# Products on single 32-wide heads become products on pairs of heads

## The chip, the cores and the metric

The program runs on one core of one Trainium2 chip. The metric is the time of one execution on the device in microseconds, lower is better. Before the change three executions took 3699.52, 3705.32 and 3710.18 us; the median is 3705.32 us.

## The reference

An RWKV-7 style attention layer is followed by an int8 feed-forward layer. The input is 2 sequences of 4096 tokens with 512 channels, in 16 heads of 32 channels. After layer norm, token shift and many projections each head runs a recurrence over time with a 32 x 32 state s:

```python
def step(s, inp):
    q_, w_, k_, v_, a_, b_ = inp
    sa = jnp.einsum('bhij,bhj->bhi', s, a_)
    s = s * w_[:, :, None, :] + sa[..., None] * b_[:, :, None, :] + v_[..., None] * k_[:, :, None, :]
    return (s, jnp.einsum('bhij,bhj->bhi', s, q_))
s0 = jnp.zeros((Bx, H, HS, HS), x.dtype)
_, y = jax.lax.scan(step, s0, (qt, wt, kt, vt, at, bt))
```

The output y is normalised per head, gated, projected by Wo, added to the input, normalised and quantised per token, and multiplied with the int8 weights:

```python
amax = jnp.max(jnp.abs(x2d), axis=-1, keepdims=True)
x_scale = jnp.maximum(amax, EPS) / 127.0
x_q = jnp.clip(jnp.round(x2d / x_scale), -128, 127).astype(jnp.int8)
acc = jax.lax.dot_general(x_q, weight_q, (((1,), (1,)), ((), ())), preferred_element_type=jnp.int32)
```

## The kernel before

The 4096 tokens are cut into 64 tiles of 64 tokens of both sequences, so 128 tokens a tile. Channels lie on the 128 partitions in 4 blocks, and a block holds 4 heads of 32 partitions, called quads. Within a tile the recurrence is solved in chunks of 32 tokens: one chunk of one block of one sequence is a group, and a tile has 16 groups, 8 for each of its two chunks.

For a group and head, the kernel makes score products of the removal keys bt and the keys kt with the decayed queries aq (`scores_b`, `scores_k`), masks them, and inverts a triangular 32 x 32 matrix by repeated squaring: `power` three times, `half_inverse`, `inverse`. Then for each of the two chunks c come value products (`from_values`), products with the old state (`from_state`), the solution (`solve_step`) and what it adds to outputs and state (`from_solutions`). All of these are fp32 products of 32 x 32 heads, each on the 32 rows and 32 columns of the array on which its head lies. Their results share two pairs of PSUM banks, `bank_a` and `bank_b`. The new state is the sum of a decayed old state `s_old`, made by GpSimd, and `s_new`, taken from PSUM by VectorE's transpose of 32 x 32 blocks; VectorE adds them in `update_state`.

The projections of 512 x 512 weights run on the whole array, in the banks `fb[0]` to `fb[3]`. The layer runs as a pipeline of tiles: one call of `tile_step(i)` mixes the inputs of tile i+1, projects tile i, solves the recurrence of tile i-1 and finishes tile i-2. Each engine has its own `tile_step`, a list of calls written out by hand. An engine takes its instructions strictly in that order and waits on counting semaphores; `count(m, n, k)` is the value that stands for the k-th of n signals of tile m. So the lists set the order of everything. There are no branches: the program of all 64 tiles is written out in full.

In the profile's lines, ScalarE's operations all stand in line 492, VectorE's two-operand ones in 705, GpSimd's products in 383. Several scratch tiles (pt, te, the old and new state and others) live in the space of the int32 weights and show as w_ffn_int. The single-head products are lines 1126 (scores), 1146 (powers), 1154 (half inverse), 1162 (inverse), 1173 (values), 1180 (state), 1189 (solve), 1199 (solutions); 1046 is the transpose of the normalised input xn, 1022 a projection, 1209 the one by Wo.

Of the kernel before, what the change touches and what calls it, by code (L numbers as in the profile page):

```python
# [34 lines left out]
def rwkv_ffn_kernel(nc, a, out):  # L35
# [11 lines left out]
    with ExitStack() as ctx:  # L47
# [36 lines left out]
        sig_floor = sb("sig_floor", [P, 1])  # L84

# [26 lines left out]
        aq = sb("aq", [P, G, 2, CHUNK])  # L112
# [7 lines left out]
        def in_spare(groups):  # L120
# [6 lines left out]
        plast = sb("plast", [P, G])  # L127
# [14 lines left out]
        u_sb = sb("u_sb", [P, GS, HS])  # L142
        state = [sb(f"state{n}", [P, GS, HS]) for n in range(2)]
        s_old = in_spare(GS)
        s_new = in_spare(GS)
# [45 lines left out]
         v_teT, v_t, v_rhs, v_snew, v_state, v_rkv) = (  # L191
            sem(f"v_{n}") for n in
            "pl vraw vsum vT qkT rk blT klT pm km e ptT sums te t4 tx teT t rhs snew state rkv".split())
        a_pw, a_u, a_y, a_g = (sem(f"a_{n}") for n in "pw u y g".split())
        g_qk, g_qkf, g_rkv, g_sold = (sem(f"g_{n}") for n in "qk qkf rkv sold".split())
# [59 lines left out]
        def quad(h):  # L255
            return slice(HS * h, HS * h + HS)

# [62 lines left out]
        def _(pool):  # L320
# [13 lines left out]
            def constants():  # L334
                pool.memset(w_hwa[:], 0.0).then_inc(zeroed, 1)
                pool.memset(w_hk[:], 0.0).then_inc(zeroed, 1)
                for t in (w_dec2, w_wa2, w_k2):
                    pool.memset(t[:], 0.0).then_inc(zeroed, 1)
                for t in (ident, ident_bf, one_wa, one_k):
                    then(pool.memset(t[:], 0.0))  # L340
# [16 lines left out]
            def masks():  # L357
# [3 lines left out]
                for h in range(QH):  # L361
# [14 lines left out]
                                        ident_half[:].unsqueeze(1).to_broadcast([P, G, HALF]),  # L376
                                        ALU.mult).then_inc(masks_done, 1)
# [19 lines left out]
            def kept_keys(i):  # L397
                pool.wait_ge(v_k, count(i, 1, 0))
                pool.wait_ge(a_ma, count(i, 1, 1))
                mul(kept[:], ga[:], gma[:]).then_inc(g_keep, 1)  # L400
# [46 lines left out]
            def tile_step(i, mix=True, project=True, solve=True, finish=True):  # L447
                j, m, n = i + 1, i - 1, i - 2
                if solve:
                    bonus(m)  # L450
                    weighted_bonus(m)
# [4 lines left out]
                if solve:  # L456
                    decayed_state(m, 0)
                if finish:
                    add_bonus(n)
                if solve:  # L460
                    bonus_values(m)
                if project:
                    undecayed(i)
                if finish:
                    norm2_rstd(n)
                    residual_bias(n)
                if solve:
                    decayed_state(m, 1)
# [21 lines left out]
        def _(act):  # L490
# [98 lines left out]

            def solution(m, c):  # L590
                act.wait_ge(p_u, count(m, NC, c + 1))
                run(u_sb[:], step_part(c, SOL), ACT.Copy).then_inc(a_u, 1)

            def outputs(m, c):

                act.wait_ge(v_snew, count(m, NC, c + 1))
# [34 lines left out]
            def tile_step(i, mix=True, project=True, solve=True, finish=True):  # L631
                j, m, n = i + 1, i - 1, i - 2
                if finish:
                    squared_heads(n)
                if project:
                    keys(i)
                    a_gate(i)
                    ma_gate(i)
                    squares(i)
                if solve:  # L640
# [6 lines left out]
                if solve:  # L647
                    power(m, 1)
                if project:
                    log_sigmoid(i)  # L650
                if finish:
                    head_affine(n)
                if project:
                    mk_gate(i)
                    values(i)
                if mix:
                    normalised(j)
                if project:
                    log_squares(i)
                if solve:  # L660
                    power(m, 2)
                if mix:
                    front_transposed(j)
                if project:
                    exponentials(i)
# [674 lines left out]
```

## Time and profile before

| what | value |
|---|---|
| median of three executions | 3705.32 us |
| the profiled execution | 3701.22 us, span 3698.3 us |
| mean granted clock of TensorE | 0.954 of full speed |
| TensorE matmul records | 104,641, busy 3098.7 us |
| VectorE busy | 2667.4 us |
| ScalarE busy | 1788.4 us, of it 655.6 in 511 table loads |
| GpSimd busy | 1282.1 us |

The span is the time from the first to the last instruction; busy time is the union of an engine's instructions. A matmul's end is modelled, so records of TensorE overlap and their means exceed their spacing: the busy time of a group over its count is the spacing. An fp32 product of the program is two records, each with a weight load of its own. Idle time in square brackets stands before the instruction of its row, with what released it.

### The profile page before, as it was taken

The numbers are of one execution on the slowest core, as the hardware profiler recorded it, in microseconds if no ns is written. First come the engines' busy times: TensorE is split into PE (matmuls) and PEld (weight loads), VectorE is DVE, ScalarE is ACT, GpSimd is POOL, SyncE is SP. The second block draws the span as 40 slices with busy tenths as digits, with TensorE's granted clock in tenths as the row PEclk, the third lists the DMA queues.
The fourth block names the chain that finished last, engine by engine and source line by source line (L and its number), as shares of the span: only waits on it lengthen the run. The fifth ranks groups of instructions, "written<-read, shape, count | busy, mean of one in ns | idle before, by whom it ended". The sixth has DMA issues, their size and how long they took to land.

```text
span 3698.3 us, 223242 instructions
## 1 busy us (share of the span) xinstructions
PE 3098.7 (84%) x104641; PEld 2719.9 (74%) x104704; DVE 2667.4 (72%) x5507; ACT 1788.4 (48%) x3071; POOL 1282.1 (35%) x1219
## 2 busy tenths in 40 slices
PE   6888788888888888888888888888888888888885
PEld 5777677777777777777777777777777777777774
DVE  4777777776777776777777777777777777777775
ACT  3454454553554544545545545455455454454451
POOL 3333333333333333333333333333333333333332
PEclk9999999999999999999999999999999999999997
DMA  3000000000000000000000000000000000000000
GB/s 105 14 15 18 15 21 18 16 21 15 18 18 18 19 18 15 21 19 15 21 16 18 18 18 18 18 15 21 18 15 18 18 18 18 15 21 18 15 15 17
DMA packets 39536, 73.05 MB, mean 20 GB/s; under 512 B 9812, under 2 KB 10836, under 8 KB 38616
## 3 DMA queue, kind: packets, MB, share of 16 engines
q1 hardware_dynamic: 38616, 58.77, 5.8%
q8 instruction: 823, 13.48, 1.5%
q14 instruction: 97, 0.79, 0.1%
HBM read 41.97 MB, written 16.78 MB: 16 GB/s over the span
## 4 chain that ended last, share of the span: by engine, by line
PE 63%; ACT 19%; issue 14%; DVE 2%; SPq 1%; DMA 0%; POOL 0%; POOLq 0%; ACTq 0%
PE bank L1022 15%; ACT L492 9%; PE bank L1209 7%; PE bank_a L1146 5%; PE bank_b L1126 4%; PE bank_a L1126 3%; PE bank_a L1173 3%; PE bank L1029 3%; ACT yc L492 3%; PE bank_b L1199 2%; PE bank_b L1173 2%; PE bank_a L1162 2%; PE bank_a L1154 2%; PE bank_a L1199 2%; PE bank L1065 2%
## 5 line engine op out<-in xcount | busy, mean ns | idle before, releaser
L492 ACT ACT_TABLE_LOAD x511 | 655.6, 1283 | 21.0 <-DVE shift L722 11.9
L383 POOL TENSOR_TENSOR w_ffn_int<-state,plast 128x256 f32<-128x256 f32 x128 | 94.3, 737 | 590.5 <-DVE plast L795 468.4
L492 ACT ACTIVATE pw<-bank_a 128x512 f32<-128x512 f32 x192 | 113.5, 591 | 335.8 <-PE bank_a L1146 335.3
L1209 PE MATMUL bank<-w_o,yc 128*128 128x512 f32 x512 | 260.0, 633 | 9.4 <-DVE yc L705 9.3
L1146 PE MATMUL bank_a<-pw,w_ffn_int 32*32 32x64 f32 x16384 | 258.6, 215 | 6.4 <-DVE pw L705 4.6
L1022 PE MATMUL bank<-xm_rg,w_r 128*128 128x128 f32 x2048 | 259.1, 281 | 0.6 <-issue 0.6
L1022 PE MATMUL bank<-xm_v,w_v 128*128 128x128 f32 x2048 | 255.8, 278 | 0.0
L1146 PEld LDWEIGHTS bank_a<-pw,w_ffn_int 32*32 32x32 f32 x16384 | 236.3, 105 | 23.5 <-DVE pw L705 5.0
L830 DVE STREAM_TRANSPOSE w_ffn_int<-bank_a 128x512 f32<-128x512 f32 x192 | 137.2, 714 | 156.9 <-ACT pw L492 155.5
L1146 PE MATMUL bank_a<-first,w_ffn_int 32*32 32x64 f32 x8192 | 142.0, 217 | 128.3 <-issue 128.3
L1022 PEld LDWEIGHTS bank<-xm_rg,w_r 128*128 128x128 f32 x2048 | 248.0, 198 | 1.7 <-issue 1.7
L1022 PE MATMUL bank<-xm_k,w_k 128*128 128x128 f32 x2048 | 241.4, 277 | 3.4 <-issue 3.4
L1022 PEld LDWEIGHTS bank<-xm_v,w_v 128*128 128x128 f32 x2048 | 238.6, 192 | 5.8
L1022 PEld LDWEIGHTS bank<-xm_k,w_k 128*128 128x128 f32 x2048 | 236.1, 194 | 3.7 <-issue 3.7
L1146 PEld LDWEIGHTS bank_a<-first,w_ffn_int 32*32 32x32 f32 x8192 | 124.0, 106 | 128.2 <-issue 128.2
L383 POOL TENSOR_TENSOR qkT<-qkT,faaaa_T 128x512 f32<-128x512 f32 x64 | 81.2, 1268 | 388.5 <-DVE qkT L871 388.5
L492 ACT ACTIVATE u_sb<-bank_a 128x256 f32<-128x256 f32 x64 | 24.6, 385 | 357.1 <-PE bank_a L1189 357.1
L1126 PE MATMUL bank_b<-aq,kt 32*32 32x64 f32 x8192 | 138.7, 215 | 63.2 <-issue 63.2
L705 DVE TENSOR_TENSOR first<-bank_a,mask_b 128x1024 f32<-128x1024 f32 x64 | 78.4, 1225 | 138.8 <-PE bank_a L1126 138.8
L1126 PEld LDWEIGHTS bank_b<-aq,kt 32*32 32x32 f32 x8192 | 119.4, 105 | 80.3 <-issue 73.7
L386 POOL TENSOR_TENSOR xm_wa<-xm_wa,xT 128x512 f32<-128x512 f32 x64 | 75.3, 1177 | 262.6 <-DVE xm_wa L740 262.6
L492 ACT ACTIVATE gate<-bank 128x512 f32<-128x512 f32 x64 | 38.3, 598 | 264.1 <-PE bank L1029 264.1
(197 smaller groups left out, 8166.8 us busy)
## 6 DMA issues: line engine op xcount, KB each, us to landing
xin<-in_x SPq DMA_DIRECT2D x128, 128.0 KB, 2.6
xres<-in_x SPq DMA_DIRECT2D x128, 128.0 KB, 2.8
out<-o_sb SPq DMA_DIRECT2D x128, 128.0 KB, 2.4
w_ffn_int<-in_weight_q SPq DMA_DIRECT2D x1, 2048.0 KB, 10.7
w_k<-in_Wk SPq DMA_DIRECT2D x1, 1024.0 KB
w_r<-in_Wr SPq DMA_DIRECT2D x1, 1024.0 KB
w_v<-in_Wv SPq DMA_DIRECT2D x1, 1024.0 KB
w_o<-in_Wo SPq DMA_DIRECT2D x1, 1024.0 KB, 13.4
```

The costliest lines, as they stand in the source:

```text
L383: return nc.gpsimd.tensor_tensor(out_, in0, in1, ALU.mult)
L386: return nc.gpsimd.tensor_tensor(out_, in0, in1, ALU.add)
L492: return nc.scalar.activation(out_, in_, func, **kw)
L705: return V.tensor_tensor(out_, in0, in1, op)
L830: V.transpose(pt, pairs(bank_a)[:, :, 0, :]).then_inc(v_ptT, 1)
L1022: ins = mm(bank[:, o * n:(o + 1) * n], weights[:, k, o * P:(o + 1) * P], x[:, k].rearrange("p b t -> p (b t)"), start=(k == 0), stop=(k == ...
L1029: ins = mm(bank[:, o * TOK:(o + 1) * TOK], weights[:, o * P:(o + 1) * P], hidden[:], start=True, stop=True)
L1126: ins = mm(bank[q, 64 * n:64 * n + 64], keys_[q, g, :], aq[q, g].rearrange("p j t -> p (j t)"), start=True, stop=True)
L1146: ins = mm(bank_a[q, 64 * n:64 * n + 64], pt[q, g, :], source[q, g, 0:2].rearrange("p j t -> p (j t)"), start=True, stop=True)
L1173: mm(bank[q, 4 * CHUNK * j:4 * CHUNK * j + 3 * CHUNK], vT[q, g, :], km[q, g].rearrange("p j t -> p (j t)"), start=(j % 4 == 0), stop=False ...
L1199: ins = mm(bank[q, 4 * CHUNK * j + CHUNK:4 * CHUNK * j + 3 * CHUNK], u_sb[q, j, :], first[q, g, 2:4].rearrange("p j t -> p (j t)"), start= ...
L1209: ins = mm(fb[0][:], yc[:, k * TOK:(k + 1) * TOK], w_o[:, k, :], start=(k == 0), stop=(k == KB - 1))
```

## The change

Pairs of heads are put on 64 rows and 64 columns of the array. For that the operand that stays in the array must be block-diagonal: ScalarE writes it twice, once scaled by a vector that is 1 on the even heads and 0 on the odd, once with the opposite. This is done for bt and kt (score products), for the values vT and for the solutions u. The decayed state is made in the same form by scaling with plast, which now carries the parity. The query tile aq gets a third part, an identity, so that the state product also writes the decayed old state into the place of the new one in PSUM; the addition on VectorE goes, and `update_state` only transposes. The decayed state of the second chunk is made by VectorE instead of GpSimd. Powers, half inverse, inverse and solve stay as they were. The lists of all four engines are rearranged, and an explicit load of a table with both logarithm and exponential stands ahead of the exponentials.

```diff
+        parity = sb("parity", [P, 2])
...
-        aq = sb("aq", [P, G, 2, CHUNK])
+        aq = sb("aq", [P, G, 3, CHUNK])
...
+        bt2, kt2 = (in_spare(2 * G).rearrange("p (g h) t -> p g h t", h=2) for _ in range(2))
...
+                nc.gpsimd.tensor_tensor(aq[:, :, 2, :], ident32[:].unsqueeze(1).to_broadcast([P, G, HS]),
+                                        ident32[:].unsqueeze(1).to_broadcast([P, G, HS]),
                                         ALU.mult).then_inc(masks_done, 1)
...
-            def decayed_state(m, c):
-                if c == 0:
-                    pool.wait_ge(v_pl, count(m, 1, 1))
-                pool.wait_ge(v_state, count(m, NC, c + 1))
-                pl = plast[:].rearrange("p (g c) -> p g c", c=NC)[:, :, c:c + 1].to_broadcast([P, GS, HS])
-                mul(s_old, state[c][:], pl).then_inc(g_sold, 1)
+            def decayed_state(m):
+                pool.wait_ge(v_pl, count(m, 1, 1))
+                pool.wait_ge(v_state, count(m, NC, 1))
+                pl = plast[:].rearrange("p (g c) h -> p g c h", c=NC)[:, :, 0, :].unsqueeze(3).to_broadcast(
+                    [P, GS, 2, HS])
+                mul(s_old2[:], state[0][:].unsqueeze(2).to_broadcast([P, GS, 2, HS]), pl).then_inc(sold, 1)
...
+            def by_parity(out_, in_):
+                run(out_[:, :, 0, :], in_, ACT.Identity, scale=parity[:, 0:1])
+                return run(out_[:, :, 1, :], in_, ACT.Identity, scale=parity[:, 1:2])
+
             def solution(m, c):
                 act.wait_ge(p_u, count(m, NC, c + 1))
-                run(u_sb[:], step_part(c, SOL), ACT.Copy).then_inc(a_u, 1)
+                by_parity(u2, step_part(c, SOL)).then_inc(a_u, 1)
+
+            def removal_pairs(m):
+                act.wait_ge(v_b, count(m, 1, 1))
+                act.wait_ge(p_sb, count(m, 1, 0))
+                by_parity(bt2, bt[:]).then_inc(a_b2, 1)
...
+            def exp_tables():
+                nc.scalar.preload_act_table_set("natural_log_exp_and_others")
...
             def update_state(m, c):
                 dve.wait_ge(p_s, count(m, NC, c + 1))
-                V.transpose(s_new, step_part(c, NEW)).then_inc(v_snew, 1)
-                dve.wait_ge(v_snew, count(m, NC, c + 1))
-                dve.wait_ge(g_sold, count(m, NC, c + 1))
-                tt(state[(c + 1) % 2][:], s_new, s_old, ALU.add).then_inc(v_state, 1)
+                V.transpose(state[(c + 1) % 2][:], step_part(c, NEW)).then_inc(v_state, 1)
+
+            def decayed_state(m):
+                dve.wait_ge(v_state, count(m, NC, 2))
+                pl = plast[:].rearrange("p (g c) h -> p g c h", c=NC)[:, :, 1, :].unsqueeze(3).to_broadcast(
+                    [P, GS, 2, HS])
+                tt(s_old2[:], state[1][:].unsqueeze(2).to_broadcast([P, GS, 2, HS]), pl, ALU.mult).then_inc(sold, 1)
...
             def scores(bank, keys_):
-                for n, g, q in ALL:
-                    ins = mm(bank[q, 64 * n:64 * n + 64], keys_[q, g, :],
-                             aq[q, g].rearrange("p j t -> p (j t)"), start=True, stop=True)
+                for n, g, q in head_pairs([(g, g) for g in range(G)]):
+                    ins = mm(bank[q, 64 * n:64 * n + 64], both(keys_[q, g]),
+                             both(aq[q, g, 0:2]), start=True, stop=True)
...
-                for j, g, q in step_systems(c):
-                    ins = mm(bank[q, 4 * CHUNK * j:4 * CHUNK * j + 2 * CHUNK], s_old[q, j, :],
+                for j, g, q in step_pairs(c):
+                    ins = mm(bank[q, 4 * CHUNK * j:4 * CHUNK * j + 3 * CHUNK], both(s_old2[q, j]),
                              aq[q, g].rearrange("p j t -> p (j t)"), start=False, stop=False, skip_group_check=True)
...
                 if solve:
                     scores_b(m)
+                    scores_k(m)
                 if project:
                     gates(i)
                 if solve:
-                    scores_k(m)
                     power(m, 0)
```

What the engines' lists say now is best seen in three places. The first is TensorE, from the third power (source pw, result in bank_a) on. Before, the value products (km, vT) stand directly ahead of the half inverse (L1154), and the state product (L1180) ahead of the inverse (L1162):

```order
L1146 MATMUL bank_a<-pw,w_ffn_int 32x64 x64
L1046 MATMUL bank<-ident,xn 128x128 x4
L1209 MATMUL bank<-w_o,yc 128x512 x2
L1173 MATMUL bank_b<-km,vT 32x96 x32
L1154 MATMUL bank_a<-pw,w_ffn_int 32x32 x64
L1209 MATMUL bank<-w_o,yc 128x512 x2
L1022 MATMUL bank<-mix,w_maa 128x128 x4
L1180 MATMUL bank_b<-aq,w_ffn_int 32x64 x32
L1162 MATMUL bank_a<-pw,w_ffn_int 32x16 x64
```

After the change (L1209 is the power, L1237 values, L1217 half inverse, L1225 inverse, L1244 state, L1273 the projection by Wo):

```order
L1209 MATMUL bank_a<-pw,w_ffn_int 32x64 x64
L1237 MATMUL bank_b<-km,vT 64x96 x16
L1104 MATMUL bank<-ident,xn 128x128 x4
L1070 MATMUL bank<-xm_rg,w_r 128x128 x4
L1273 MATMUL bank<-w_o,yc 128x512
L1217 MATMUL bank_a<-pw,w_ffn_int 32x32 x64
L1273 MATMUL bank<-w_o,yc 128x512 x2
L1070 MATMUL bank<-mix,w_maa 128x128 x4
L1225 MATMUL bank_a<-pw,w_ffn_int 32x16 x64
L1273 MATMUL bank<-w_o,yc 128x512
L1244 MATMUL bank_b<-aq,s_old 64x96 x16
```

The value products stand ahead of the transposes of xn, with a block of queries behind them, and the state product comes behind the inverse.

The second is ScalarE, from the second power's copy (pw) on. Before:

```order
L492 ACTIVATE pw<-bank_a 128x16x32
L492 ACT_TABLE_LOAD
L492 ACTIVATE lnsig<-sig,sig_floor 128x512
L492 ACTIVATE yc<-yc,ln_b,ln_w 128x128 x4
L492 ACT_TABLE_LOAD
L492 ACTIVATE gmk<-bank 128x512
L492 ACTIVATE val<-bank 128x512
L492 ACTIVATE xn<-xin,shift,rs 128x512
```

After:

```order
L504 ACTIVATE pw<-bank_a 128x16x32
L504 ACTIVATE yc<-yc,ln_b,ln_w 128x128 x4
L504 ACTIVATE vT<-vT,parity 128x16x32 x2
L504 ACT_TABLE_LOAD
L504 ACTIVATE lnsig<-sig,sig_floor 128x512
L504 ACTIVATE xn<-xin,shift,rs 128x512
L504 ACTIVATE pw<-bank_a 128x16x32
L504 ACTIVATE val<-bank 128x512
```

The pairs of values (vT, twice) have come in; mk's gate gmk with its table load is gone from here, and the third power's copy and val stand behind xn.

The third is VectorE, around the first mixed input xm_wa. Before:

```order
L909 TENSOR_SCALAR x2n<-xres,mv,rs 128x512
L911 TENSOR_REDUCE qs<-x2n 128x1
L913 TENSOR_SCALAR qs<-qs 128x1
L915 RECIPROCAL qs<-qs 128x1
L919 TENSOR_SCALAR x2n<-x2n,qs 128x512
L921 TENSOR_SCALAR q_bf<-x2n 128x512
L740 SCALAR_TENSOR_TENSOR xm_wa<-bank,maa,xx 128x128 x4
L856 STREAM_TRANSPOSE rhs_sb<-bank_a 128x256
L740 SCALAR_TENSOR_TENSOR xm_k<-bank,maa,xx 128x128 x4
```

After:

```order
L900 STREAM_TRANSPOSE state<-bank_b 128x256
L744 TENSOR_TENSOR s_old<-state,plast 128x512
L779 SCALAR_TENSOR_TENSOR xm_wa<-bank,maa,xx 128x128 x4
L952 TENSOR_SCALAR x2n<-xres,mv,rs 128x512
L954 TENSOR_REDUCE qs<-x2n 128x1
L956 TENSOR_SCALAR qs<-qs 128x1
L958 RECIPROCAL qs<-qs 128x1
L896 STREAM_TRANSPOSE rhs_sb<-bank_a 128x256
L962 TENSOR_SCALAR x2n<-x2n,qs 128x512
L964 TENSOR_SCALAR q_bf<-x2n 128x512
L779 SCALAR_TENSOR_TENSOR xm_k<-bank,maa,xx 128x128 x4
```

The quantiser (x2n, qs, q_bf) stood ahead of xm_wa and now stands behind it, cut by the second right-hand side rhs_sb.

## Rows read from the trace of the kernel before

**Rows 1.** The page: busy engines and chain; a window: engines' busy us, granted clock, DMA.

```profile
PE 3098.7 (84%) x104641; PEld 2719.9 (74%) x104704; DVE 2667.4 (72%) x5507; ACT 1788.4 (48%) x3071; POOL 1282.1 (35%) x1219
...
PE 63%; ACT 19%; issue 14%; DVE 2%; SPq 1%; DMA 0%; POOL 0%; POOLq 0%; ACTq 0%
...
100.00:3600.00 3500.00, 2977.49 (x101195) 2619.24 (x101252) 2569.40 (x5305) 1728.77 (x2968) 1223.17 (x1111) 0.96 0.07 18
```

**Rows 2.** The waits of TensorE: us in total, times, longest us.

```profile
PE bank_a L1146 <- issue: 129.8, 76, 2.5
PE bank L1046 <- ACT xn L492: 78.4, 63, 14.3
PE bank_a L1162 <- issue: 67.7, 39, 2.4
PE bank_b L1126 <- issue: 63.2, 64, 1.8
PE bank_a L1154 <- issue: 47.6, 36, 2.3
PE bank_b L1199 <- ACT u_sb L492: 37.2, 64, 0.6
PE bank_b L1189 <- issue: 32.3, 31, 1.5
PE bank_a L1199 <- issue: 22.6, 26, 1.5
```

**Rows 3.** The timeline of TensorE: start, us, group, [idle before].

```profile
1809.85 1.10 PE L1180 MATMUL bank_a<-aq,w_ffn_int 32*32 32x64 f32 x64
...
1824.23 0.42 PE L1126 MATMUL bank_b<-aq,kt 32*32 32x64 f32 x16
1825.46 1.77 PE L1126 MATMUL bank_b<-aq,kt 32*32 32x64 f32 x112 [0.80 <-issue]
1827.05 0.40 PE L1146 MATMUL bank_a<-first,w_ffn_int 32*32 32x64 f32 x15
1829.63 1.77 PE L1146 MATMUL bank_a<-first,w_ffn_int 32*32 32x64 f32 x113 [2.19 <-issue]
...
1835.11 2.06 PE L1146 MATMUL bank_a<-pw,w_ffn_int 32*32 32x64 f32 x128
...
1851.43 0.25 PE L1154 MATMUL bank_a<-pw,w_ffn_int 32*32 32x32 f32 x5 [1.71 <-issue]
```

**Rows 4.** The page's DMA queues: packets, MB, share of 16 engines.

```profile
q8 instruction: 823, 13.48, 1.5%
```

**Rows 5.** A window of 2 us: busy us by engine, PEclk, DMA.

```profile
1806.00:1808.00 2.00, 2.00 (x45) 1.77 (x48) 1.83 (x6) 0.28 (x1) 0.52 (x1) 0.50 0.04 12
```

**Rows 6.** Groups of instructions, TensorE: busy us, mean ns, idle before.

```profile
L1022 PE MATMUL bank<-xm_rg,w_r 128*128 128x128 f32 x2048 | 259.1, 281 | 0.6 <-issue 0.6
...
L1146 PE MATMUL bank_a<-pw,w_ffn_int 32*32 32x64 f32 x16384 | 258.6, 215 | 6.4 <-DVE pw L705 4.6 <-issue 1.5
...
L1173 PE MATMUL bank_b<-km,vT 32*32 32x96 f32 x4096 | 97.8, 242 | 0.8 <-DVE km L810 0.4 <-issue 0.4
```

**Rows 7.** Groups of instructions, ScalarE.

```profile
L492 ACT ACT_TABLE_LOAD x511 | 655.6, 1283 | 21.0 <-DVE shift L722 11.9
...
L492 ACT ACTIVATE xn<-xin,shift,rs 128x512 f32<-128x512 f32 x64 | 52.2, 815 | 0.0
...
L492 ACT ACTIVATE u_sb<-bank_b 128x256 f32<-128x256 f32 x64 | 24.6, 385 | 54.3 <-PE bank_b L1189 53.6
```

**Rows 8.** The timeline of ScalarE, first power's copy to xn.

```profile
1831.47 0.60 ACT L492 ACTIVATE pw<-bank_a 128x512 f32<-128x512 f32 x1 [4.79 <-PE bank_a L1146]
...
1843.98 0.82 ACT L492 ACTIVATE xn<-xin,shift,rs 128x512 f32<-128x512 f32 x1
```

**Rows 9.** The timeline of VectorE, first mixed input to the decayed queries.

```profile
1809.99 1.13 DVE L740 SCALAR_TENSOR_TENSOR xm_wa<-bank,maa,xx 128x128 f32<-128x128 f32 x4 [1.86 <-PE bank L1065]
...
1817.54 0.68 DVE L705 TENSOR_TENSOR aq<-r_raw,pdec 128x512 f32<-128x512 f32 x1
```

More of the change, by code:

```diff
@@ L338, in constants @@
                     pool.memset(t[:], 0.0).then_inc(zeroed, 1)
+                then(pool.memset(parity[:], 1.0))
+                for h in range(QH):
+                    q = quad(h)
+                    then(pool.memset(parity[q, 1 - h % 2:2 - h % 2], 0.0))
                 for t in (ident, ident_bf, one_wa, one_k):
@@ L632, in tile_step @@
                 j, m, n = i + 1, i - 1, i - 2
+                if solve:
+                    removal_pairs(m)
+                    key_pairs(m)
+                if project:
+                    keys(i)
                 if finish:
@@ L648, in tile_step @@
                     power(m, 1)
+                if finish:
+                    head_affine(n)
+                if solve:
+                    value_pairs(m)
                 if project:
                     log_sigmoid(i)
[L651 to L655, printed above, removed]
                 if mix:
                     normalised(j)
-                if project:
-                    log_squares(i)
                 if solve:
                     power(m, 2)
+                if project:
+                    values(i)
                 if mix:
@@ L957, in tile_step @@
                 if project:
+                    decay_sums(i)
+                if solve:
+                    bonus_rows(m)
+                    power(m, 2)
+                if project:
                     key_decay(i)
-                if solve:
-                    bonus_sums(m)
-                    token_major_keys(m)
-                    power(m, 2)
                 if mix:
@@ L966, in tile_step @@
                     half_inverse(m)
+                    inverse(m)
                 if project:
@@ L970, in tile_step @@
                     right_hand_sides(m, 0)
-                    inverse(m)
+                    bonus_sums(m)
                 if finish:
@@ L1036, in _, with head_pairs, step_pairs, both @@
             ALL = systems([(g, g) for g in range(G)])
+            def head_pairs(groups):
+                return [(n, g, two_heads(h)) for n, g in groups for h in range(QH // 2)]
             def step_systems(c):
                 return systems([(j, j * NC + c) for j in range(GS)])
+            def step_pairs(c):
+                return head_pairs([(j, j * NC + c) for j in range(GS)])
+            def both(t):
+                return t.rearrange("p h t -> p (h t)")
             def transposed_input(i):
@@ L1073, in hidden, with keys @@
                 full(fb[(3, 2)[n]], w, x, [0]).then_inc(p_hid, 1)
-            def keys(i):
-                pe.wait_ge(g_xm, count(i, 4, XK + 1))
-                pe.wait_ge(v_xm, count(i, 4, XRG + 1))
-                full(fb[0], w_k, xm[XK], range(KB)).then_inc(p_k, 1)
+            def keys(i, blocks):
+                if blocks[0] == 0:
+                    pe.wait_ge(g_xm, count(i, 4, XK + 1))
+                    pe.wait_ge(v_xm, count(i, 4, XRG + 1))
+                ins = full(fb[0], w_k, xm[XK], blocks)
+                if blocks[-1] == KB - 1:
+                    ins.then_inc(p_k, 1)
             def gates(i):
@@ L1167, in from_values @@
                 if c == 0:
+                    pe.wait_ge(a_vT2, count(m, 1, 1))
                     pe.wait_ge(v_klT, count(m, 1, 1))
@@ L1261, in tile_step @@
                 if solve:
+                    inverse(m)
+                if finish:
+                    project_out(n, [3])
+                if solve:
                     from_state(m, 0)
-                    inverse(m)
                     output_gate(m)
                     solve_step(m, 0)
-                    from_solutions(m, 0)
                 if project:
```

140 lines of the change are left out of this document (82 added, 58 removed).

## The prediction

> **What bounds the kernel now.** I read the busy shares first [rows 1], then the chain of waits, then the list of who waited for whom on TensorE, and last one tile in the timeline. The reader is to see in the first that no engine is full: TensorE 84%, VectorE 72%, ScalarE 48%. The chain says 63% TensorE, 19% ScalarE and 14% "issue", which is time in which an engine waits for nothing that the profile shows. There are 104,641 matmul records for 64 tiles, 1635 a tile, since each fp32 product of the code is two records. Between 100 and 3600 us 101,195 of them ran [rows 1], so a steady tile takes 3500 x 1635 / 101,195 = 56.6 us. All terms below are for one such tile.
>
> TensorE stands still for two reasons [rows 2]. The larger is "issue" ahead of or inside the products on single heads: 129.8 + 67.7 + 63.2 + 47.6 + 32.3 + 22.6 = 363 us, 5.7 us a tile. The other is the transposed input waiting for ScalarE's xn: 78.4 us, 1.2 us a tile.
>
> The timeline shows what the "issue" gaps are [rows 3]. The group of 128 records at 1824.23 breaks after 16 of them for 0.80 us; the next group breaks after 15 for 2.19 us. From one restart (1825.46) to the break are 112 + 15 = 127 records. Each record has a weight load of its own, so that is 254 instructions. From the restart at 1829.63 to that at 1851.43 are 636 records, five times 127. Instructions arrive on their own DMA queue in 823 packets of 13.48 MB, 16.4 KB each [rows 4]; 104,641 records with their loads, over 823 packets, are 254 to a packet. I conclude that TensorE eats its program in blocks of 256 and halts when the next is late. From restart to restart with the shortest work between them pass 1829.63 - 1825.46 = 4.2 us, so I take 4 us as the time in which a block comes: whoever spends less than 4 us on 128 records waits for the rest. 128 full products of 128 columns take about 16 us and never wait; 128 single-head records take 2.0 us (the group at 1835.11 [rows 3]) and can wait 2 us. The Trainium skill ("Runtime: NRT & Kernel Launch", Instruction fetch mechanics) has the same blocks of 256 instructions, and says that crossing into a new one costs little and is mostly hidden. The trace disagrees on the cost; by that rule the change would earn nothing here, which is the third rival.
>
> After two gaps within the 3 us before 1804 the granted clock falls to 0.50 of 2.4 GHz, the lower level of 1.2 GHz [rows 5]. Over the steady part it is 0.96 [rows 1], so 8% of the time is at half rate, and costs up to 4% of 56.6 = 2.3 us a tile.
>
> **The change part by part.**
>
> *Fewer, larger products.* Scores take 32 products instead of 64, twice; value, state and solution products 16 instead of 32, twice each. That is 160 products, 320 records and 640 instructions fewer of 3270 a tile. What one of the new records costs no row shows. The nearest rows [rows 6]: 64 columns on 32x32 come every 258.6/16384 = 15.8 ns, four of them side by side, so 63 ns on each quarter; 96 columns come every 97.8/4096 = 23.9 ns, 95 ns on a quarter; 128 columns on the whole array every 259.1/2048 = 126 ns. So a column costs about 1 ns in the part of the array that it streams over, and parts run side by side. Two 64-row tiles side by side give one record of 64 columns every 31 ns: half as many records, twice the spacing, the same time (2.0 us for a score group). Lower end of the unknown: 15.8 ns, as now per record, which would save 1.0 us on each score group and 6 us a tile in all. Upper end: the two tiles do not overlap, 63 ns (second rival). I take 31 ns, since it follows the price of a column that all three rows share. By this the busy time of these products does not change at all.
>
> The Trainium skill ("TensorEngine Tiling (Array Packing)", Key Properties) says that a change of tiling mode drains TensorE. The power group at 1835.11 stands between 128x128 groups; it takes 2.06 us, 16.1 ns a record against 15.8 on the mean, with no idle ahead [rows 3]. As I count the order, the mode changes 22 times a tile before and 24 times after. By rule and row alike that term is under 0.2 us.
>
> *State carried by identity columns.* The state product streams 96 columns instead of 64: the time of the value products, 64 x 23.9 ns = 1.5 us [rows 6], instead of 1.1 (at 1809.85 [rows 3]); twice, so about +0.9, and 1.0 with its part of the rest. VectorE loses two additions of 256 elements and gains one product of 512; GpSimd loses one product of two. VectorE's 2667.4/64 = 41.7 us a tile [rows 1] stay as they are.
>
> *Late instruction blocks.* Scores to first power were 128 + 32 + 128 + 128 = 416 records in 7.1 us. Now they are 64 + 64 + 32 + 128 = 288 in the same 7.1 us. The scores alone, 128 records in 4.0 us, no longer wait; only gates and first power (160 records in 3.1 us) do. A block that lies wholly in there wants 4 us and has 2.0 to 2.6, and only some positions of the block border do this: I average 1.0 us. In the second half, half-inverse and inverse (128 records each, denser than the powers) keep 12 large records of 2 us between them; the 128 records of value products ahead are 32 in the same 1.5 us, and the state, solve and solution part has 340 records in 11.6 us, above 4 us a block. I average 0.7 us there and 0.8 us for the two later powers and the solves. 5.7 - 2.5 = 3.2 us saved. Bounds: nothing saved (rival three), all 5.7 saved (rival four).
>
> *ScalarE.* It makes block-diagonal pairs: six copies of 512 elements with a scale per partition, and one more of 256 for each solution. The nearest row with such a scale is xn, 815 ns; a plain copy of 256 is 385 [rows 7]. That is 6 x 0.77 to 6 x 0.815 = 4.6 to 4.9 us, plus 0.8. Against it stands one table load of 1283 ns less: 511 loads now, 447 in the order of the new program, 7 a tile instead of 8. ScalarE goes from 28 to about 32.5 us of the tile and stays far from full; what counts is where. The pairs of bt and kt run while TensorE does the key products (32 records of 126 ns, 4.0 us). The pairs of values run ahead of xn, but a load, mk's gate and val leave that stretch: from the first power's copy to xn's end it is 13.3 us now (1831.47 to 1844.80 [rows 8]). The two copies I take at 0.6 us each (0.77 at most, twice the row of 256): 13.3 - 1.28 - 1.2 + 1.6 = 12.4 after. TensorE meanwhile gets 1.5 us of value products ahead of the transposes. So the wait for xn goes: -1.2 us. What is late next is the third power's copy, which now stands behind xn; I find it 0.6 us ahead of need. The solutions: the first had no cover and waited (37.2 us in all, 0.6 a tile [rows 2]); it now has gate_hidden's 1.0 us. The second loses its cover of 1.1 us for the short transposes of the quantised rows, 0.4 us, and needs 0.8 us of ScalarE: +0.7. With 0.7 us for the inverse, which meets VectorE's half-inverse pieces sooner, and for the pairs of keys, new waits cost 0.8 us net.
>
> *VectorE's turn of the tile.* The quantiser's four pieces move behind the first mixed input. From that group to the end of aq took 8.2 us (1809.99 to 1818.22 [rows 9]); it now holds the quantiser and a transpose more, some 3.5 us, and is about 12 us. TensorE has 13 us from there to the scores. It fits by about 1 us; if it does not, that is rival one.
>
> *Clock.* With half of the gaps gone I give back 1.0 of the 2.3 us.
>
> Sum: -3.2 + 1.0 - 1.2 + 0.8 - 1.0 = -3.6 us, 53.0 us a tile. Of the 64 tiles some 62 count in full, as filling and draining tiles lack parts: -223 us. The profiled execution took 3701.2 us with a span of 3698.3; the median of the runs is 3705.3, 0.1% more, which I leave out. 3701 - 223 = 3478, rounded to 3475 us.
>
> **The rivals.**
> 1. VectorE or ScalarE becomes the bound at the turn of the tile, or at the third power: about 2 us of new wait a tile. For it speaks that both margins above are under 1 us and VectorE is busy 41.7 of 53. 55.0 us a tile, 3600 us.
> 2. The 64x64 products do not run side by side: scores +2.0 us twice, value and state +1.5 four times, solutions +1.0 twice, +12 us. Less the 5.7 us of gaps, which such slow records would hide, and the clock and xn: about 61.5 us a tile, 4000 us, slower. It decides from the point where a 64-column record comes every 42 ns instead of 31 (3.6 us / 320 records). Against it: every narrower shape in the trace overlaps its row groups.
> 3. Instruction blocks do not set the gaps, and they and the clock stay: 1.0 - 1.2 + 0.8 = +0.6 us, 3740 us, slower by 1%. Against it: the breaks stand 254 to 256 instructions apart.
> 4. The gaps all go, and with them the clock's dips: another 3.2 us less, or the same sum by records faster than 31 ns. 49.5 us a tile, 3260 us.
>
> **How the numbers follow.** Forecast 0.50, its own range 3400 to 3550; rival one 0.20, rival two 0.05, rival three 0.05, rival four 0.17; the last 0.03 is for no change, within 0.3%, which is what a measurement can tell. Faster holds forecast, rivals one and four: 0.87. Slower 0.10. The range reaches down to near rival four and up past rival one: 3280 to 3640.
>
> **What would show it.** Right: 1315 matmul records a tile; 64-column records on 64x64 about 31 ns apart, the score group 2.0 us; "issue" ahead of single-head products under 3 us a tile, still 256 instructions apart; hardly a wait for xn; granted clock near 0.98; ScalarE about 2080 us busy, VectorE near 2670. Wrong: a score group of 1 or of 4 us; gaps as long with fewer instructions; new waits of TensorE for the pairs or for VectorE's aq over 1 us a tile.

## The result, and the profile after

The changed kernel takes 3240.39 us, the median of 8 executions (3237.14 to 3248.53), against 3710.26 us of the kernel before beside it. The ratio is 0.8738, with a 95% interval of 0.8725 to 0.875: 12.6% faster, or 470 us. The forecast was 3475 us with a range down to 3280, so the time lies below the range; even the fourth rival, 3260 us, was not low enough.

From the page of the changed kernel: busy time by engine, granted clock in 40 slices, the queue that brings instructions, and the chain.

```profile
span 3242.8 us, 182672 instructions
...
PE 3024.3 (93%) x84161; PEld 2675.1 (82%) x84224; DVE 2625.6 (81%) x5443; ACT 1974.0 (61%) x3519; POOL 1270.1 (39%) x1161
...
PEclk9999999999999999999999999999999999999998
...
q8 instruction: 664, 10.88, 1.4%
...
PE 92%; issue 3%; ACT 2%; DVE 2%; POOL 0%; POOLq 0%; ACTq 0%; DVEq 0%
```

The reader is to see that TensorE is now busy 93% of the span instead of 84%, and carries 92% of the chain instead of 63%. There are 84,161 records, 1315 a tile as forecast. The instruction queue brings 664 packets instead of 823 [rows 4], in the ratio of TensorE's instructions. "Issue" in the chain has gone from 14% to 3% [rows 1].

The steady part, and two groups of products in their new form (columns as in the groups ahead of the prediction):

```profile
100.00:3100.00 3000.00, 2852.07 (x79890) 2527.52 (x79949) 2482.48 (x5156) 1875.11 (x3343) 1187.95 (x1031) 1.00 0.07 19
```

```profile
L1187 PE MATMUL bank_b<-aq,w_ffn_int 64*64 64x64 f32 x4096 | 130.1, 218 | 0.0
L1244 PE MATMUL bank_b<-aq,s_old 64*64 64x96 f32 x2048 | 105.1, 251 | 4.0 <-issue 3.2
...
L1237 PE MATMUL bank_b<-km,vT 64*64 64x96 f32 x2048 | 102.4, 247 | 2.5 <-issue 2.5
```

A steady tile takes 3000 x 1315 / 79,890 = 49.4 us, where it took 56.6. The granted clock is 1.00 where it was 0.96 [rows 1]. The 64-column records on 64x64 come every 130.1/4096 = 31.8 ns, twice the 15.8 ns of single heads [rows 6], so the products themselves became no cheaper. The value products take 50 ns a record, against 23.9 for half the work.

The waits of TensorE, the counterpart of [rows 2]:

```profile
PE bank_a L1253 <- DVE rhs_sb L896: 41.2, 64, 0.6
PE bank_a L1209 <- issue: 35.7, 43, 1.7
PE bank_a L1263 <- ACT u L504: 35.0, 64, 0.9
PE bank L1104 <- ACT xn L504: 14.6, 1, 14.6
```

All of TensorE's waits for "issue" add up to 80 us, where all of them (the six groups of [rows 2] and smaller ones) made 425 before. xn is waited for once, at the start, instead of 63 times. The second solution and its right-hand side are now the longest repeated waits for data. Two of the three "issue" gaps in one tile of the timeline:

```profile
1799.79 1.74 PE L1209 MATMUL bank_a<-pw,w_ffn_int 32*32 32x64 f32 x110
1803.00 0.41 PE L1209 MATMUL bank_a<-pw,w_ffn_int 32*32 32x64 f32 x10 [1.47 <-issue]
...
1840.15 2.08 PE L1187 MATMUL bank_a<-aq,w_ffn_int 64*64 64x64 f32 x64
1842.07 2.03 PE L1187 MATMUL bank_b<-aq,w_ffn_int 64*64 64x64 f32 x64
...
1847.39 0.66 PE L1209 MATMUL bank_a<-first,w_ffn_int 32*32 32x64 f32 x33 [0.72 <-issue]
```

A score group is 2.0 us, as before, with half the records. The gap of 0.72 us stands where two gaps of 0.80 and 2.19 us stood [rows 3]. From the restart at 1803.00 to the next one, at 1826.03 (0.50 us, among the rows left out), are 635 records, five times 127: the distance in instructions is the old one.

**Where the 455 us between the two spans are.** Idle time of TensorE fell from 3698.3 - 3098.7 = 600 us to 218: "issue" -345, xn -64, all other waits +26 (87 to 113). Its busy time fell by 74 us, although the state products took 54 us more, so the rest of its work ran 128 us shorter. The clock can account for that: at a mean granted clock of 0.954 up to 0.046 x 3698 = 170 us are lost, at 0.992 up to 0.008 x 3243 = 26 us. This is an estimate and not a clean split, as the busy time of single groups also moved with their neighbours (the xm_rg products went from 259 to 285 us).

### The profile page after: what moved, and what is told of

It is laid out like the page before. It is cut to its first block, busy times and chain, and to the rows that moved or that the text cites. A ratio compares the mean times of both kernels' runs of the same rounds, so it can differ in the third digit from the quotient of the medians.

```text
span 3242.8 us, 182672 instructions
## 1 busy us (share of the span) xinstructions
PE 3024.3 (93%) x84161; PEld 2675.1 (82%) x84224; DVE 2625.6 (81%) x5443; ACT 1974.0 (61%) x3519; POOL 1270.1 (39%) x1161
## 4 chain that ended last, share of the span: by engine, by line
PE 92%; issue 3%; ACT 2%; DVE 2%; POOL 0%; POOLq 0%; ACTq 0%; DVEq 0%
PE bank L1070 30%; PE bank_a L1209 12%; PE bank L1273 8%; PE bank L1077 4%; PE bank_a L1187 4%; PE bank_b L1187 4%; PE bank_b L1244 3%; PE bank_b L1237 3%; PE bank_a L1237 3%; PE bank_a L1244 3%; PE bank_a L1217 2%; PE bank_a L1225 2%; PE bank L1123 2%; PE bank_a L1263 2%; PE bank_b L1263 2%
## 5 line engine op out<-in xcount | busy, mean ns | idle before, releaser
L504 ACT ACTIVATE u<-bank_a,parity 128x256 f32<-128x256 f32 x128 | 53.6, 470 | 386.7 <-PE bank_a L1253 386.7
L1070 PE MATMUL bank<-xm_rg,w_r 128*128 128x128 f32 x2048 | 285.3, 282 | 3.1 <-issue 2.3
L1209 PE MATMUL bank_a<-pw,w_ffn_int 32*32 32x64 f32 x16384 | 263.9, 216 | 21.8 <-issue 17.0
L1273 PE MATMUL bank<-w_o,yc 128*128 128x512 f32 x512 | 268.5, 625 | 12.1 <-DVE yc L744 9.3
L1209 PEld LDWEIGHTS bank_a<-pw,w_ffn_int 32*32 32x32 f32 x16384 | 239.6, 106 | 41.0 <-issue 20.7
L1070 PEld LDWEIGHTS bank<-xm_rg,w_r 128*128 128x128 f32 x2048 | 248.9, 191 | 27.3 <-issue 16.4
L504 ACT ACTIVATE u<-bank_b,parity 128x256 f32<-128x256 f32 x128 | 53.7, 470 | 341.8 <-PE bank_b L1253 341.8
L399 POOL TENSOR_TENSOR yc<-yc,rkv 128x512 f32<-128x512 f32 x64 | 82.0, 1281 | 323.8 <-ACT yc L504 323.8
L396 POOL TENSOR_TENSOR kept<-ga,gma 128x512 f32<-128x512 f32 x64 | 81.5, 1274 | 309.7 <-ACT ga L504 309.7
L396 POOL TENSOR_TENSOR kkp<-kk,pinv 128x512 f32<-128x512 f32 x64 | 75.3, 1176 | 290.6 <-DVE kk L744 290.6
L396 POOL TENSOR_TENSOR kmod<-kraw,pinv 128x512 f32<-128x512 f32 x64 | 77.2, 1207 | 260.3 <-ACT pinv L504 260.3
L399 POOL TENSOR_TENSOR o_sb<-o_sb,x2b 128x512 f32<-128x512 f32 x64 | 81.5, 1273 | 199.1 <-DVE o_sb L968 199.1
L1209 PE MATMUL bank_a<-first,w_ffn_int 32*32 32x64 f32 x8192 | 134.1, 215 | 19.6 <-issue 18.7
L399 POOL TENSOR_TENSOR xm_wa<-xm_wa,xT 128x512 f32<-128x512 f32 x64 | 89.6, 1399 | 128.7 <-DVE xm_wa L779 128.7
```

Of the source, the lines that this page charges most:

```text
L396: return nc.gpsimd.tensor_tensor(out_, in0, in1, ALU.mult)
L399: return nc.gpsimd.tensor_tensor(out_, in0, in1, ALU.add)
L504: return nc.scalar.activation(out_, in_, func, **kw)
L1070: ins = mm(bank[:, o * n:(o + 1) * n], weights[:, k, o * P:(o + 1) * P], x[:, k].rearrange("p b t -> p (b t)"), start=(k == 0), stop=(k == ...
L1209: ins = mm(bank_a[q, 64 * n:64 * n + 64], pt[q, g, :], source[q, g, 0:2].rearrange("p j t -> p (j t)"), start=True, stop=True)
L1273: ins = mm(fb[0][:], yc[:, k * TOK:(k + 1) * TOK], w_o[:, k, :], start=(k == 0), stop=(k == KB - 1))
```

## The experiments

Each kernel was timed in three rounds beside the kernel before; times below are medians. The kernel before lay between 3662 and 3680 us in these series, and at 3710 us beside the changed kernel. So a difference of times across series is uncertain by about 1%, some 40 us; the ratios and the parts read from one trace do not suffer from that. The experiments are about three things: late blocks of 256 instructions, the granted clock, and ScalarE's list. An "issue" gap is idle time of TensorE for which the profile shows no wait.

**Single products again, one part at a time.** The changed kernel with its lists, its pairs and their waits; only the loops of the products differ. For the scores:

```diff
-                for n, g, q in head_pairs([(g, g) for g in range(G)]):
-                    ins = mm(bank[q, 64 * n:64 * n + 64], both(keys_[q, g]),
+                for n, g, h in heads_of([(g, g) for g in range(G)]):
+                    q = quad(h)
+                    ins = mm(bank[q, 64 * n:64 * n + 64], keys_[q, g, h % 2, :],
                              both(aq[q, g, 0:2]), start=True, stop=True)
```

Value, state and solution products take vT2[q, g, h % 2], s_old2[q, j, h % 2] and u2[q, j, h % 2] in the same way.

> The changed kernel with its lists, its ScalarE pairs and its 96-column state product, but all changed products written again as one product per head on 32x32, from the same pair tiles: 160 products a tile more, 1635 matmul records instead of 1315. Theory A (late instruction blocks of 256, whose number and density set the gaps, and the gaps set the clock): gaps of 'issue' come back to 5 us a tile or more, granted clock back to about 0.96, 55 to 57 us a tile, about 3600 us. Rival B (the rearranged lists made the gain, the form of the products is neutral): 3240 us, within 1%. The streaming time of the products themselves should be the same in both: a score group 2.0 us of busy time.

> As the run with all single products, but only the two score groups are single: 64 products, 256 instructions a tile more than the changed kernel. Theory A: the dense run of scores, gates and first power gets its gaps back (3 us a tile), the rest stays: about 52.5 us a tile, 3430 us, clock 0.98. Rival B: 3240 us.

> As the run with all single products, but only value, state and solution products are single: 96 products, 384 instructions a tile more than the changed kernel, spread over 20 us of the tile. Theory A: gaps come back around half inverse, inverse and solves (2 us a tile), 51.5 us a tile, 3370 us. Rival B: 3240 us.

| kernel | us | ratio to before | records a tile | all "issue" us | clock |
|---|---|---|---|---|---|
| changed | 3240 | 0.874 [0.873, 0.875] | 1315 | 80 | 0.992 |
| scores single | 3411 | 0.929 [0.924, 0.933] | 1444 | 230 | 0.991 |
| steps single | 3434 | 0.935 [0.930, 0.940] | 1508 | 191 | 0.976 |
| all single | 3616 | 0.984 [0.980, 0.988] | 1636 | 341 | 0.971 |

Waits of TensorE with all products single:

```profile
PE bank_a L1216 <- issue: 91.5, 90, 2.0
PE bank_b L1194 <- issue: 73.8, 60, 1.8
PE bank_a L1262 <- DVE rhs_sb L896: 41.3, 64, 0.7
```

The gaps are back in the powers and the second score group (L1194), and the waits for data are what they were in the changed kernel (41.3 for 41.2). The rest of the change with single products (the lists, ScalarE's pairs and the wider state product) brings 1.6% of 12.6%. Its "issue" is 341 us at 1636 records a tile, where the kernel before had 425 at 1635: so some 84 us of the gaps went with the lists, and the larger part needs the larger products. Theory A holds in sign and place in all three; sizes hold for the first two (3616 for 3600, 3411 for 3430). Two details missed: the clock with single scores stayed at 0.991, where 0.98 was expected, and the third is 64 us slower than expected, as its clock fell to 0.976. Both come up again below. Rival B, 3240 us each time, is out.

**The new products in the old lists.**

```diff
     (ScalarE's list of the kernel before; + is what the pairs add to it)
+                if solve:
+                    removal_pairs(m)
+                    key_pairs(m)
                 if finish:
                     squared_heads(n)
...
                     head_affine(n)
+                if solve:
+                    value_pairs(m)
```

> The changed products (pairs, 96-column state) in the lists of the kernel before on all four engines; ScalarE's pairs of bt and kt stand first in its list, the pairs of values behind the affine, VectorE's decayed state behind the first state update. 1315 records a tile. Theory A: the gaps of 'issue' are at most 2 us a tile as in the changed kernel, clock 0.98 or more; ScalarE's wait for xn is back and grows by the pairs (2 to 3 us a tile), so 52 us a tile, about 3420 us. Rival B: as slow as before or slower, 3700 us.

The lists of the other three engines are the old ones too. It took 3594 us, ratio 0.978 [0.974, 0.982]. "Issue" is 143 us in all, a little above the 2 us a tile that I allowed. But the clock is 0.960, and ScalarE's stretch to xn has become the bound:

```profile
PE bank L1100 <- ACT xn L504: 153.8, 64, 14.7
PE bank_b L1259 <- ACT u L504: 66.0, 64, 1.1
PE bank_a L1183 <- issue: 44.4, 62, 1.5
```

The chain of waits in one tile shows it from the first power's copy to xn:

```profile
1831.55 0.60 ACT pw L504
...
1841.86 1.23 ACT vT L504 x2
...
1843.10 1.28 ACT L504
...
1844.39 0.03 ACT gmk L504
...
1845.48 0.71 ACT xn L504
```

So each half of the change alone is worth little: without the larger products, 3616 (1.6%); without the new lists, 3594 (2.2%); both, 3240. With single products in the new lists the gaps of the instruction stream remain (341 us); with pairs in the old lists the wait for xn does (154 us), and the clock is low in both. Theory A was right on the gaps and wrong on the time by 174 us.

**One move in ScalarE's old list.**

```diff
                     squares(i)
+                    mk_gate(i)
...
-                    mk_gate(i)
                     values(i)
```

> The pairs in the lists of the kernel before, with one move in ScalarE's list: mk's gate goes up behind the squares, as in the changed kernel, which takes one table load and one copy, 1.9 us, out of the stretch from the first power's copy to xn. Theory E (with the late blocks gone, this stretch of ScalarE bounds the old lists): the wait of TensorE for xn falls from 153.8 us to under 60, the clock rises to 0.97 or more, total 3440 to 3500 us against 3594. Rival F (the old lists lose elsewhere): within 30 us of 3594.

3464 us, ratio 0.943 [0.940, 0.945], 130 us less. The move does more than the expectation says: ScalarE makes 383 table loads instead of 511, two fewer a tile. One stood ahead of gmk in this stretch; the other stood right behind xn, ahead of the third power's copy and of the transposed input, and is no longer needed either. The wait for xn is 35.3 us for 153.8, the clock 0.974 for 0.960. TensorE's idle time fell by 70 us only (446 to 376), as "issue" rose from 143 to 184 us; its busy time fell by 62 us (3149.3 to 3087.6) with the same products, which goes with the higher clock. Theory E is borne out, but which of the two loads brought how much is not separated.

224 us to the changed kernel remain. By the traces 157 us of them are idle time ("issue" 184 for 80, xn 35 for 15, other waits 140 for 113), and 63 us are busy time at the lower clock. No experiment splits the other moves in the lists.

**Longer waits ahead of the second solution products.**

```diff
+                if c == 1:
+                    nc.scalar.preload_act_table_set("natural_log_exp_and_others")
                 by_parity(u2, step_part(c, SOL)).then_inc(a_u, 1)
```

The second kernel has another load, of a second table, behind the first.

> The changed kernel with one table load (1.28 us) that ScalarE does between the end of the second solve and its two copies of the solution, so TensorE's gap ahead of the second solution products grows from 0.54 to about 1.8 us in every tile; another load falls where ScalarE is idle. Theory C (the clock falls only where a gap or a group of gaps gets near 2 us within 3 us, and its price is then added): gap +1.3 us a tile, 83 us, and since the half microsecond of the solve's own wait stands 1.2 us ahead, the clock falls in many tiles: granted clock under 0.98, total 3340 to 3430 us. Rival D (the clock's loss is in proportion to idle time, as the prediction gave it back): +83 us and 20 us more, 3340 us, clock 0.985.

> As the run with one load, with two loads one after another, 2.57 us: the gap ahead of the second solution products is about 3.1 us. Theory C: the clock falls in every tile for 3 to 5 us, 0.95 to 0.96 in the mean, 3240 + 165 + 64 x 2 = 3530 us. Rival D: 3240 + 165 + 40 = 3445 us, clock 0.98.

| kernel | us | wait for u, us | more than changed: wait | more than changed: time | clock |
|---|---|---|---|---|---|
| changed | 3240 | 35.0 | | | 0.992 |
| one load | 3392 | 117.3 | 82 | 151 | 0.965 |
| two loads | 3514 | 199.6 | 165 | 274 | 0.953 |

Four windows of the kernel with two loads (length; busy of TensorE, its loads, VectorE, ScalarE, GpSimd; granted clock):

```profile
1822.00:1824.00 2.00, 1.16 (x70) 0.89 (x68) 1.90 (x6) 0.56 (x1) 0.00 (x0) 1.00 0.03 8
1824.00:1826.00 2.00, 0.00 (x0) 0.00 (x0) 2.00 (x8) 2.00 (x2) 1.54 (x2) 1.00 0.00 0
1826.00:1828.00 2.00, 1.09 (x20) 1.09 (x22) 2.00 (x7) 1.33 (x4) 1.64 (x2) 0.68 0.00 0
1828.00:1830.00 2.00, 2.00 (x23) 1.88 (x20) 2.00 (x3) 0.00 (x0) 0.68 (x1) 0.50 0.00 0
```

TensorE is idle from 1823.8 to 1826.9. By the clock column, with 0.96 in the next window, the clock is at 1.2 GHz from about 1826.7 to 1830.2. One load adds 82 us of waiting, and TensorE's busy time rises by 74 us (3024.3 to 3098.7) with the same products; two loads add 165 us, and busy time rises by 107 us (to 3131.7). So the waiting added to this gap, 1.2 us behind another of 0.64 us, cost 1.9 times its length with one load, where the gap is 1.8 us, and 1.65 times with two, where it is 3.1 us. Rival D, in proportion to idle time, gave 3340 and 3445 and is out. Theory C gave 3340 to 3430 and 3530, which fits these two runs.

It does not fit the runs with single products. From the kernel with single scores, two rows of its waits; from the kernel with single steps, a part of the timeline and the window of 2 us behind it, with the clock at 0.54:

```profile
PE bank_a L1216 <- issue: 88.3, 89, 2.0
PE bank_b L1194 <- issue: 81.9, 64, 2.3
```

```profile
1000.05 0.41 PE L1261 MATMUL bank_a<-rhs_sb,tx 32*32 32x32 f32 x27 [0.64 <-DVE rhs_sb L896]
1000.83 0.52 PE L1261 MATMUL bank_a<-rhs_sb,tx 32*32 32x32 f32 x37 [0.37 <-issue]
...
1002.28 1.93 PE L1272 MATMUL bank_a<-first,u 32*32 32x64 f32 x64 [0.61 <-ACT u L504]
```

```profile
1002.00:1004.00 2.00, 1.72 (x64) 1.69 (x64) 2.00 (x8) 0.72 (x2) 2.00 (x2) 0.54 0.04 8
```

Counted in the traces from 150 us to 100 us before the end, gaps above 0.3 us only:

| kernel | idle, us | gaps above 1.5 us | falls of the clock |
|---|---|---|---|
| changed | 138 | 1 | 3 |
| scores single | 282 | 27 | 7 |
| steps single | 238 | 2 | 24 |
| one load | 209 | 61 | 49 |

With single scores most gaps near 2 us passed without a fall; with single steps the clock fell mostly behind several shorter gaps close together, 0.64, 0.37 and 0.61 us in the rows above. So neither the sum of the idle time nor the length of the longest gap tells what the clock will do, and what does is not shown. In the changed kernel two waits of 0.64 and 0.54 us stand close together in every tile, and its clock is 0.992.

**Where the borders of blocks stand.** To the changed kernel's TensorE program were added waits on a semaphore long reached, ahead of the key, query and value products. The code asks for seven waits ahead of most products; the instruction queue brings 700 packets of 256 for 664, which agrees with three instructions each:

```diff
                 for o in blocks:
                     for k in range(KB):
+                        if pad:
+                            fill(PAD + (pad > 1 and o < EXTRA))
                         ins = mm(bank[:, o * n:(o + 1) * n], weights[:, k, o * P:(o + 1) * P],
```

> The changed kernel with 152 instructions a tile added to TensorE's program, waits on a semaphore that has long been reached, three ahead of each of the 48 key, query and value products of 128 rows (and a fourth ahead of eight key products), where TensorE has 4 us of work for 64 instructions. A tile is then 2816 = 11 x 256 instructions long instead of 2664, so that every border of a block falls on the same product in every tile. This one has no shift. Theory A (late blocks of 256): a gap stands at the same few places in all 60 full tiles, or at none of them; the four shifts (0, 64, 128, 192) differ by 1 to 3%, the best at or below 3200 us, the worst near 3300; against the changed kernel this shift can go either way. Rival B (gaps come from something else than borders): all four agree within 0.3% and stand above 3240 us by what the waits cost.

> As the run without a shift, with 64 such instructions once ahead of the steady tiles, so that all borders stand 64 instructions earlier in the tile. Theory A: another time than the other shifts by up to 3%, gaps at other products. Rival B: the same time as the other shifts.

> As the run without a shift, with all borders 128 instructions earlier. Theory A: another time than the other shifts by up to 3%, gaps at other products. Rival B: the same time as the other shifts.

> As the run without a shift, with all borders 192 instructions earlier. Theory A: another time than the other shifts by up to 3%, gaps at other products. Rival B: the same time as the other shifts.

They took 3609, 3602, 3609 and 3617 us (ratios 0.983 to 0.987): all alike, as rival B said, where theory A had 3200 to 3300 us and differences of 1 to 3%. With 152 in each of 62 tiles an added instruction costs near (3609 - 3240) / 9424 = 39 ns, which the large products did not hide. But the gaps do not speak for rival B. The value products in three successive tiles of the kernel without a shift:

```profile
527.04 0.38 PE L1244 MATMUL bank_b<-km,vT 64*64 64x96 f32 x3
528.77 1.45 PE L1244 MATMUL bank_b<-km,vT 64*64 64x96 f32 x29 [1.35 <-issue]
...
583.22 0.54 PE L1244 MATMUL bank_b<-km,vT 64*64 64x96 f32 x7
584.82 1.28 PE L1244 MATMUL bank_b<-km,vT 64*64 64x96 f32 x25 [1.06 <-issue]
...
639.89 0.71 PE L1244 MATMUL bank_b<-km,vT 64*64 64x96 f32 x11
641.35 1.12 PE L1244 MATMUL bank_b<-km,vT 64*64 64x96 f32 x21 [0.75 <-issue]
```

The group breaks after 3, 7 and 11 records, and in the next two tiles after 15 and 19: four records, eight instructions, later in each tile. The tile is eight short of 11 x 256; I had counted the four fp32 transposes as two records each, and they are one each. So the borders wandered through the tile in all four kernels, and these four runs could not tell the theories apart by their times. The next kernel adds the eight:

> As the runs with added waits, with eight more in every tile (a fourth ahead of each of the 16 key products of 128 rows). In the four runs before, each gap stood four records later than in the tile before, so their tile was 2808 instructions long and not 2816: the four transposes of the fp32 input are one record each and had been counted as two. With eight more the tile is 2816 = 11 x 256. Theory A: all gaps above 0.3 us now stand inside the same groups at the same record in every full tile, give or take one record. Rival B: they wander or are scattered. The time says little (3610 to 3640 us), as each wait costs near 38 ns.

```profile
PE bank L1077 <- issue: 17.3, 57, 5.5
PE bank L1280 <- issue: 17.0, 36, 0.9
```

Between 300 us and the end 35 gaps above 0.3 us are left, 34 of them after the first record of the same projection by Wo (L1280). The powers, which had the most before, have none. "Issue" is 39 us in all, for 107 in the kernel without a shift. The kernel takes 3571 us, ratio 0.972 [0.969, 0.975]: with eight instructions more in each tile it is 31 to 46 us faster than the four with wandering borders, where the expectation had 3610 to 3640 us and nothing for the gaps. A shift of eight instructions in the length of the tile stopped the wandering, as borders every 256 instructions demand. That the gaps belong to such borders is thereby shown, and not only argued from distances.

## Why the prediction was wrong

- What bounds the kernel: the late blocks of 256 instructions and ScalarE's stretch to xn are as read; the experiments with fixed borders and with the moved gate show both.
- **The price of the new products, 31 ns a record:** right, 31.8. The state product's third part: right, 1.0 us a tile forecast, 54 us in 64 tiles measured.
- **Late instruction blocks, the first step that failed.** The mechanism was right and the term too small. It said 3.2 x 62 = 198 us saved, and 345 went. Of the missing 147 us, 62 were in smaller groups that the sum left out: it added six groups of [rows 2] to 363 us, and all together were 425. Some 75 us are that less was left than the 2.5 us a tile, 155 us, of the prediction: 80 us in all. The clearest part is gates and first power, where 1.0 us a tile was to stay and 18.7 us in all, 0.3 a tile, stayed. The last 10 us are 62 tiles for 64. The term took one figure, 4 us, for the arrival of a block and averaged over the positions of the border. In the trace of the kernel before, 116 pairs of restarts one block apart lie between 3.3 and 5.8 us from each other, with a median of 3.9. Why so little was left was not tested.
- **The clock, the second.** The term gave back 1.0 of 2.3 us a tile, 62 us, in proportion to the gaps. Nearly all came back: the granted clock is 0.992, and TensorE's other work ran 128 us shorter. The runs with table loads and with single products show that the loss is not in proportion to idle time.
- xn: right, 64 us for 74. The third power's copy, which I named as next to be late, does not show as a wait.
- New waits: the second solution and its right-hand side are where they were expected, 26 us net against 50.
- VectorE at the turn of the tile: it fits, as said; no wait for aq shows. ScalarE is busy 1974 us for 2080 forecast, VectorE 2626 for 2670.
- Rivals: the second (no overlap) and third (gaps without blocks) are out. The fourth, all gaps and all dips, was nearest, and it was given 0.17, while the range stopped at 3280, above the 3260 us that the prediction itself had worked out for it. Its sum also holds a slip: the terms leave 2.5 us of gaps and 1.3 of clock, 3.8 us more and not 3.2, which gives 49.2 us a tile and 3242 us. That this meets the measured 3240 is in part luck: 80 us of gaps and 26 us of clock did stay, and smaller groups that no term held made up for them.

The Trainium skill ("Runtime: NRT & Kernel Launch", Instruction fetch mechanics) holds that crossing a 16 KiB block is mostly hidden. The size of a block agrees with 16.4 KB a packet. The cost does not agree: 425 us of "issue" in 3698 before.

Of what the time between restarts is made up, the packets of the instruction queue show a part. Before the 277 "issue" gaps above 0.5 us of the kernel before (from 150 us on), the last packet started 2.2 to 2.9 us ahead of the restart, with a median of 2.5, and ended 1.2 to 1.6 us ahead of it (both for nine in ten). The next packet started 1.2 us behind the restart in the median. Together that is 3.7 us, near the 3.9 between restarts one block apart: the fetch of the next block seems to start only once a block is entered. What sets the two distances stays open. Open is also whether the last 80 us can be had: in the kernel with fixed borders 39 us are left, but the instructions that fixed them cost near 40 ns each, and cheaper filling was not tried. Open too: which gaps make the clock fall, and what the moves in the lists other than mk's gate bring one by one.

## What to carry to other kernels

In a program written out in full, count TensorE's instructions, not only its work. Where 128 matmul records with their loads (64 small fp32 products) took less than about 4 us here, the next block of 256 instructions came late, and half as many products of twice the size were faster at equal streaming time. Look at gaps and the granted clock together: a fall of the clock can cost nearly as much as the wait ahead of it (82 us of waiting, 74 us of longer work), or little (27 gaps above 1.5 us at a clock of 0.991), so read it from a trace of the kernel at hand. And two limits can hide each other: either half of this change alone was worth 1.6% or 2.2%, both together 12.6%.

## What the runs showed of the hardware

- Row groups of 64 rows stream side by side as those of 32 do: 64 columns every 31.8 ns on 64x64, every 15.8 on 32x32.
- Instructions that only wait on a semaphore already reached, three ahead of each product of 128 columns, cost near 40 ns each, although TensorE has two records of 126 ns for each product.
- Instructions of TensorE came in blocks of 256; with tiles of 11 x 256 instructions, 34 of 35 gaps stood at the same record of the tile.
- A packet of the instruction queue starts 2.2 to 2.9 us ahead of the restart of TensorE that follows it, and the next one 1.2 us behind the restart in the median (277 gaps of the kernel before).
- An activation copy of 256 elements with a scale per partition takes 470 ns; two in a row, 0.84 us.
